# First tile's queries ahead of the attention loop, the other tiles' inside it, and score quads between the first keys and values

## The chip, the cores and the metric

One core of one Trainium2 chip runs the whole program. The metric is the device time of one execution in microseconds (us); lower is better. The core has five engines with queues of their own that work in order and wait for each other through semaphores: TensorE (PE), VectorE (DVE), ScalarE (ACT), GpSimd (POOL) and SyncE (SP), which issues the loads.

## What is computed

The program is one layer of a perceiver: quantised cross attention of 16 x 64 tokens over 1601 context vectors each, then retention, then a mixture of experts. Only the cross attention is touched by the change:

```python
# x (16, 64, 256), ctx (16, 1601, 256); 16 heads of 16
x = layernorm(x)
q = w8a8_linear(x, wq, bq)        # rows of x and of wq scaled to +-127 and rounded
k = ctx @ wk.T + bk
v = ctx @ wv.T + bv
scores = q k^T / 4 + mask
o = softmax(scores) v
x = x + w8a8_linear(o, wo, bo)
# then: retention over x, feed-forward with 16 experts, 4 of them picked
```

## The kernel before

The 1024 tokens are eight tiles of 128 rows, two batch elements in each. The context of an element comes in four column chunks (c = 0 to 3: 384, 384, 384 and 450 columns). POOL splits a chunk into a high and a low part (`split`, L182 and L184). From these PE makes keys (`keys`, L210, eight items an element: m = n // 4 is the half of the heads, c = n % 4 the chunk) and values (`values`, L221, seven items). ACT copies the keys' high part and the values out of the banks (`keys_high` L229, `values_out`), DVE the keys' low part (`keys_low`, L246), which frees the bank.

**The start** is a program block of its own. SP issues the loads, all weights first, then x in one piece, then context and masks. DVE quantises wq and wo together, PE turns them, and DVE then normalises, scales and rounds four tiles of x in step (`moments`, `normed`, `scaled`, `clipped`, `rounded`, L382 to L400). PE turns the rounded rows, projects them and turns the result back (L483, L489, L495), with ACT and DVE (`descaled`, L403) between. That is done for four tiles after keys and values item 1, and for the other four after item 7. POOL spreads a query into the masked layout that scores need (`spread`, L193 to L199). Keys and values of batch element 0 are made here too.

**The attention loop** is the second block. Ahead of it stand five score quads: `scores(0, 0, c)` for the four chunks and `scores(0, 1, 0)`. A quad is 12 matmuls into four banks (L705), and DVE adds the mask, takes the maximum and frees the four banks (`masked`, L929). ACT's exponential (L853) needs the maximum over all four chunks. Then come 16 slots per tile (u = 0 to 15; h = u // 4), unrolled for all eight tiles. PE's order in a slot is: two groups of turns of the probabilities (L726), keys of the next element, values (not in slots 0 and 8), two more groups of turns, one score quad, in some slots a front step, and the values product of the slot before (`pv`, L754 and L758). DVE's order is: copy of the second group of turns (L943), the keys' low part, `masked` of that slot's quad, and behind it, in some slots, token or front parts. ACT's is: attention output out, exponential, copies of turns, keys' high part, values out, copies of turns, front steps.

**Front steps** are the output projection and layer norm of the tile before: PE in slots 8, 10 and 14 (`front_pe`: turn L541, projection L545, turn L549), DVE in slots 4, 5, 11 and 13 (`front_dve`, from L578), POOL at h = 0 and 3. Slots 4 and 12 also have `tokens` (PE) and `tokens_out` (DVE).

Where the next item needs the bank of a step, PE waits for the step's eviction ahead of `keys`, as in L789 to L797:

## Time and profile before

| | us |
|---|---|
| Median of three runs | 1114.6 (1113.16 to 1117.05) |
| The profiled execution | 1115.77 |
| Its span, first to last instruction | 1114.0 |

| Engine | busy us | share | instructions |
|---|---|---|---|
| PE | 1048.9 | 94% | 11938 |
| DVE | 696.0 | 62% | 1849 |
| ACT | 626.2 | 56% | 1229 |
| POOL | 395.3 | 35% | 416 |

The program has three stages: the start up to 68.22 us, the attention loop up to about 788 us, then retention and experts. Shares are averages over all three. PEclk is the clock granted to PE, as a fraction of its upper level of 2.4 GHz; 0.50 is the lower level of 1.2 GHz. Ahead of PE's first matmul at 13.09 us the profile shows 1.00 throughout. A row of the timeline may merge instructions of one group: its duration is then from the first start to the last end. An arrow in brackets names what ended the idle time before the row.

### The profile page before, as it was taken

The numbers are of one execution on the slowest core, as the hardware profiler recorded it, in microseconds if no ns is written. First come the engines' busy times: TensorE is split into PE (matmuls) and PEld (weight loads), VectorE is DVE, ScalarE is ACT, GpSimd is POOL, SyncE is SP. The second block draws the span as 40 slices with busy tenths as digits, with TensorE's granted clock in tenths as the row PEclk, the third lists the DMA queues.
The fourth block names the chain that finished last, engine by engine and source line by source line (L and its number), as shares of the span: only waits on it lengthen the run. The fifth ranks groups of instructions, "written<-read, shape, count | busy, mean of one in ns | idle before, by whom it ended". The sixth has DMA issues, their size and how long they took to land. (4 is left out here: it accounts for less than half of the span.)

```text
span 1114.0 us, 30421 instructions
## 1 busy us (share of the span) xinstructions
PE 1048.9 (94%) x11938; PEld 915.0 (82%) x11938; DVE 696.0 (62%) x1849; ACT 626.2 (56%) x1229; POOL 395.3 (35%) x416
## 2 busy tenths in 40 slices
PE   3799999999999999999999999998889889999998
PEld 2679889898898888988889888896667778888887
DVE  6755666666766666666676666666567454555555
ACT  1546776767667777667777677776423232222322
POOL 5233252332523415234152341500325534444431
PEclk9869999999999999999999999999999699999999
DMA  5222130330303303023030330202200005333331
GB/s 169 56 75 65 28 90 4 88 81 16 91 15 83 76 16 95 16 77 81 16 91 16 80 77 16 67 2 70 63 2 2 1 3 133 114 117 99 108 122 57
DMA packets 37761, 69.01 MB, mean 62 GB/s; under 512 B 4848, under 2 KB 29168, under 8 KB 37632
## 3 DMA queue, kind: packets, MB, share of 16 engines
q1 hardware_dynamic: 37632, 67.23, 21.9%
q8 instruction: 88, 1.44, 0.5%
q14 instruction: 41, 0.34, 0.1%
HBM read 66.11 MB, written 1.11 MB: 60 GB/s over the span
## 5 line engine op out<-in xcount | busy, mean ns | idle before, releaser
L929 DVE CUSTOM_DVE_ANT_0 probs<-scores,mask 128x384 f32<-128x384 f32 (+1 forms) x384 | 200.5, 572 | 138.4 <-PE attn_out L705 77.0
L726 PE MATMUL turned<-ident_f,probs 128*128 128x128 f32 (+1 forms) x1664 | 235.0, 279 | 14.9 <-ACT probs_t L862 8.6
L853 ACT ACTIVATE probs<-probs,neg_max 128x1601 f32<-128x1601 f32 x128 | 208.4, 1629 | 13.9 <-DVE neg_max L937 13.8
L726 PEld LDWEIGHTS turned<-ident_f,probs 128*128 128x128 f32 (+1 forms) x1664 | 184.1, 141 | 29.7 <-ACT probs_t L862 9.5
L862 ACT ACTIVATE probs_t<-turned 128x512 f32<-128x512 f32 x376 | 167.4, 482 | 17.0 <-PE turned L726 17.0
L656 POOL TENSOR_TENSOR out_masked<-out_copied,group 128x512 f32<-128x512 f32 x32 | 33.3, 1041 | 289.6 <-ACT out_copied L869 289.6
L1263 PE MATMUL turned<-x_high,wgu_parts 128*128 128x512 f32 x400 | 127.7, 401 | 1.5 <-POOL wgu_parts L1042 0.9
L184 POOL TENSOR_TENSOR ctx_parts<-ctx_raw,ctx_parts 128x768 fp32r<-128x768 f32 x64 | 115.0, 1797 | 5.1
L943 DVE COPY probs_t<-turned 128x512 f32<-128x512 f32 x136 | 93.7, 689 | 18.1 <-PE turned L726 16.6
L1527 ACT ACTIVATE acts_high<-gated 128x512 fp32r<-128x512 f32 x50 | 31.6, 632 | 110.5 <-DVE gated L1416 102.2
L705 PE MATMUL scores<-keys_hi,queries 32*128 32x384 f32 (+1 forms) x768 | 87.5, 403 | 4.8 <-DVE neg_max_chunks L929 2.5
L1263 PEld LDWEIGHTS turned<-x_high,wgu_parts 128*128 128x128 f32 x400 | 72.9, 192 | 15.5 <-issue 1.2
L210 PE MATMUL kv_proj<-ctx_parts,w_kv 128*128 128x384 f32 x384 | 84.9, 357 | 0.5 <-DVE swo_b L363 0.5
L182 POOL CAST ctx_parts<-ctx_raw 128x768 fp32r<-128x768 f32 x64 | 54.8, 857 | 86.0 <-PE kv_proj L221 51.8
L221 PE MATMUL kv_proj<-w_kv,ctx_parts 128*128 128x256 f32 (+1 forms) x630 | 84.6, 282 | 0.0
L210 PE MATMUL chain<-ctx_parts,w_kv 128*128 128x384 f32 (+1 forms) x360 | 83.2, 366 | 0.0
L221 PEld LDWEIGHTS kv_proj<-w_kv,ctx_parts 128*128 128x128 f32 (+1 forms) x630 | 81.1, 181 | 1.8
L221 PE MATMUL chain<-w_kv,ctx_parts 128*128 128x256 f32 x618 | 82.5, 283 | 0.0
L705 PE MATMUL attn_out<-keys_hi,queries 32*128 32x384 f32 (+1 forms) x256 | 82.3, 401 | 0.0
L221 PEld LDWEIGHTS chain<-w_kv,ctx_parts 128*128 128x128 f32 x618 | 80.5, 189 | 0.1
L1263 PE MATMUL turned<-x_low,wgu_parts 128*128 128x512 f32 x200 | 79.8, 399 | 0.0
L929 DVE CUSTOM_DVE_ANT_0 probs<-attn_out,mask 128x384 f32<-128x384 f32 (+1 forms) x128 | 72.9, 570 | 0.0
(228 smaller groups left out, 1990.1 us busy)
## 6 DMA issues: line engine op xcount, KB each, us to landing
ctx_raw<-in_ctx_t SPq DMA_DIRECT2D x48, 384.0 KB, 3.3
mask<-in_mask SPq DMA_DIRECT2D x32, 400.2 KB, 6.4
ctx_raw<-in_ctx_t SPq DMA_DIRECT2D x16, 450.0 KB, 3.8
wgu<-in_w_gu SPq DMA_DIRECT2D x25, 256.0 KB, 3.8
combine_rows<-combine_rows SPq DMA_DIRECT2D x20, 256.0 KB, 3.7
wdn<-in_w_dn SPq DMA_DIRECT2D x25, 128.0 KB, 3.7
combine_rows<-combine_rows SPq DMA_DIRECT2D x4, 448.0 KB, 3.8
combine_rows<-combine_rows SPq DMA_DIRECT2D x4, 384.0 KB, 3.6
```

What stands on the lines that cost most here:

```text
L182: pool.tensor_copy(cx[c][:, 0], raw[c % 2][:, :, 0:CM[c]]).then_inc(s_hi, 1)
L184: pool.tensor_tensor(cx[c][:, 1], raw[c % 2][:, :, 0:CM[c]], cx[c][:, 0].bitcast(F32), ALU.subtract).then_inc(s_split, 1)
L210: mm = pe.matmul(bank[:, 0:CM[c]], w_kv[:, 0, h, a, m * P:(m + 1) * P], cx[c][:, z, a, :], start=(k == 0), stop=(k == 3 * KC - 1))
L221: mm = pe.matmul(bank[0:rows, C * h:C * (h + 1)], cx[c][:, z, a, at:at + rows], w_kv[:, 1, w, a, :], start=(k == 0), stop=(k == 3 * KC - 1))
L656: pool.tensor_tensor(om[:, :, :, :], oc[m][:, :, :, :], group[:, :].unsqueeze(1).unsqueeze(3).to_broadcast([P, 4, 2, N]), ALU.mult).then_i ...
L705: mm = pe.matmul(bank_4[j][:, 0:CM[c]], qb[s][r, m, z].rearrange("p h n -> p (h n)"), keys_part[r, m, cols], start=(k == 0), stop=(k == 2))
L726: mm = pe.transpose(bank_t[g % 2][0:rows, q * P:(q + 1) * P], sm[(u // 4) % 2][u % 4][:, lt * P:lt * P + rows], ident_f[:, :])
L853: act.activation(sm[m][j][:, :], sm[m][j][:, :], ACT.Exp, bias=nmin[:, m, j:j + 1], scale=-1.0, accum_out=sums[s][:, 4 * m + j:4 * m + j + ...
L862: act.activation(pt[u % 2][0:rows, 4 * g:4 * g + k, :], bank_t[g % 2][0:rows, 0:k * P].rearrange("p (t n) -> p t n", t=k), ACT.Copy).then_ ...
L929: dve.tensor_tensor_reduce(out=sm[m][j][:, CO[c]:CO[c] + CH[c]], in0=bank_4[j][:, 0:CH[c]], in1=mk[s][:, CO[c]:CO[c] + CH[c]], scale=-1.0, ...
L943: dve.tensor_copy(pt[u % 2][:, 4 * g:4 * g + 4, :], bank_t[g % 2][:, :].rearrange("p (t n) -> p t n", t=4)).then_inc(s_td, 1)
L1263: mm = pe.matmul(bank[:, :], wgu_p[b][:, w, g, a, :], x3[:, a, cols], start=(k == 0), stop=(k == 3 * KC - 1))
```

## The change

- The start's block goes; its work is written out as a `start()` of each engine in the loop's block. The loads are in an order of need: tile 0 of x, wq, the identity, wk, context chunk 0, wv, and so on; x of tiles 1 to 7 comes later.
- Only tile 0's queries are made ahead of the loop. ACT, no longer POOL, makes the high parts of weights and of the first element's context.
- wq and wo are quantised one after the other.
- Keys come in the order 0, 4, 1, 5, 2, 6, 3, 7, values into two banks in turn, and the five score quads stand between them; so do DVE's `masked` between its low parts.
- Queries of tile i + 1 are made in tile i of the loop: DVE part 0 in slot 9 of the tile before that, parts 1, 2, 3 behind `masked` in slots 0, 1 and 3; PE steps in slots 2, 3 and 6; ACT in slots 2 and 6; POOL at h = 3. `keys` of slots 3, 4 and 7 get a wait each.
- One set of small query tiles instead of four lanes; x is normalised in place in `o_all`.

```diff
+FIRST_KEYS = (0, 4, 1, 5, 2, 6, 3, 7)
@@ spread
+                if b % 2 == 0:
+                    pool.wait_ge(s_qset, b // 2 + 1)
@@ new helpers (k-loops and semaphore details of each as in the old start)
+            def query_pe(pe, t, step, bank):
+                if step == 0:
+                    pe.wait_ge(s_qi, t + 1)
+                    ...
+                        mm = pe.transpose(bank[:, :].bitcast(BF16)[:, k * P:(k + 1) * P], qxi[:, k * P:(k + 1) * P], ident_b[:, :])
+                elif step == 1:
+                    pe.wait_ge(s_qxit, t + 1)
+                    for k in range(KC):
+                        mm = pe.matmul(bank[:, 0:C], qxit[:, k, :], wq_qt[:, k, :], start=(k == 0), stop=(k == KC - 1))
+                else:
+                    pe.wait_ge(s_qtok, t + 1)
+                    ...
+                        mm = pe.transpose(bank[:, j * P:(j + 1) * P], o_all[:, t, j * P:(j + 1) * P], ident_f[:, :])
+                mm.then_inc(s_qf, 1)
+            def query_act(act, t, step, bank):
+                act.wait_ge(s_qf, 3 * t + step + 1)
+                ...
+                if step == 0:
+                    act.activation(qxit[:, :, :].rearrange("p k n -> p (k n)"), bank[:, :].bitcast(BF16)[:, 0:C], ACT.Copy).then_inc(s_qxit, 1)
+                else:
+                    for j in range(KC):
+                        ins = act.activation(qt_all[:, j, bass.ds(t * P, P)], bank[:, j * P:(j + 1) * P],
+                                             ACT.Identity, bias=bqd[:, j:j + 1], scale=swq[:, j:j + 1])
+                    ins.then_inc(s_qset, 1)
+            def query_dve(dve, t, part, bank=None):
+                ...
+                if part == 0:
+                    ...
+                    link(1, dve.bn_stats(qst[:, :], o))
+                    dve.bn_aggr(qmv[:, :], qst[:, :]).then_inc(s_qmv, 1)
+                elif part == 1:
+                    dve.wait_ge(s_qrs, t + 1)
+                    ...
+                    link(2, dve.tensor_scalar(o, o, qmv[:, 0:1], qrs[:, 1:2], ALU.subtract, ALU.mult))
+                    link(3, dve.tensor_reduce(qsc[:, 0:1], o, AX.X, ALU.max, apply_absolute_value=True))
+                    link(4, dve.tensor_scalar(qsc[:, 1:2], qsc[:, 0:1], 1.0 / 127.0, Q_EPS, ALU.mult, ALU.max))
+                    link(5, dve.reciprocal(qsc[:, 2:3], qsc[:, 1:2]))
+                elif part == 2:
+                    link(6, dve.tensor_scalar(o, o, qsc[:, 2:3], 127.0, ALU.mult, ALU.min))
+                    link(7, dve.tensor_scalar(o, o, -127.0, ROUND, ALU.max, ALU.add))
+                    dve.tensor_scalar(qxi[:, :], o, -ROUND, None, ALU.add).then_inc(s_qi, 1)
+                else:
+                    dve.wait_ge(s_qf, 3 * t + 2)
+                    ...
+                    dve.tensor_scalar(o, bank[:, 0:C], qsc[:, 1:2], None, ALU.mult).then_inc(s_qtok, 1)
@@ loop, POOL
+                        if h == 3 and i + 2 < TILES:
+                            query_pool(pool, i + 2)
@@ loop, PE
+                            if u == 3 and not last:
+                                pe.wait_ge(s_qxit, i + 2)
+                            if u == 4 and not last:
+                                pe.wait_ge(s_qtok, i + 2)
+                            if u == 7 and not last:
+                                pe.wait_ge(s_qset, i + 2)
                             keys(pe, 2 * i + (h + 2) // 2, 4 * (h % 2) + j, bank_v[u % 2])
 ...
+                        if u in (2, 3, 6) and not last:
+                            pe.wait_ge(s_vo, VN * (b + 1) + u % PAIRS)
+                            query_pe(pe, i + 1, {2: 0, 3: 1, 6: 2}[u], bank_v[(u + 1) % 2])
@@ loop, DVE
+                        if u in (0, 1, 3) and not last:
+                            query_dve(dve, i + 1, {0: 1, 1: 2, 3: 3}[u], bank_v[(u + 1) % 2])
+                        if u == 9 and i + 2 < TILES:
+                            query_dve(dve, i + 2, 0)
@@ start, PE
+                    weights_turned(0)
+                    query_pe(pe, 0, 0, bank_q)
+                    first_keys(0)
+                    ...
+                    query_pe(pe, 0, 1, bank_q)
+                    first_keys(4)
+                    query_pe(pe, 0, 2, bank_q)
+                    first_values(0)
+                    weights_turned(1)
+                    ...
+                    first_keys(1)
+                    first_values(1)
+                    pe.wait_ge(ev("w_copied"), 3)
+                    scores(0, 0, 0)
+                    first_keys(5)
+                    first_values(2)
+                    scores(0, 0, 1)
+                    first_keys(2)
+                    first_values(3)
+                    first_keys(6)
+                    scores(0, 0, 2)
+                    first_keys(3)
+                    first_values(4)
+                    scores(0, 0, 3)
+                    first_keys(7)
+                    first_values(5)
+                    first_values(6)
+                    scores(0, 1, 0)
@@ start, DVE (behind the quantised weights)
+                    low(0)
+                    low(4)
+                    ...
+                    low(1)
+                    masked(0, 0, 0)
+                    low(5)
+                    masked(0, 0, 1)
+                    low(2)
+                    low(6)
+                    masked(0, 0, 2)
+                    low(3)
+                    masked(0, 0, 3)
+                    low(7)
+                    query_dve(dve, 1, 0)
+                    masked(0, 1, 0)
@@ start, POOL (last lines)
+                    for c in range(2, NC4):
+                        pool.wait_ge(s_raw[c % 2], 32)
+                        split_low(pool, c, c)
+                    query_pool(pool, 1)
```

## Rows read from the trace of the kernel before

**Rows 1.** Busy time by stage: stretch, its length, busy us per engine, clock, DMA

```profile
0.00:13.09 13.09, 0.00 (x0) 0.00 (x1) 7.18 (x11) 0.00 (x0) 3.81 (x8) 1.00 0.71 226
13.09:24.60 11.51, 9.29 (x46) 7.89 (x46) 9.17 (x20) 3.04 (x4) 8.84 (x8) 1.00 0.28 86
30.30:50.87 20.57, 20.02 (x138) 17.28 (x138) 16.62 (x55) 12.45 (x31) 3.00 (x5) 0.93 0.17 47
53.10:68.22 15.12, 11.83 (x60) 7.17 (x60) 9.37 (x36) 1.77 (x3) 12.18 (x11) 0.52 0.45 130
68.22:74.37 6.15, 6.15 (x31) 5.29 (x31) 2.38 (x8) 3.99 (x7) 0.00 (x0) 0.50 0.04 16
68.22:788.00 719.78, 706.75 (x9355) 630.09 (x9356) 463.40 (x1388) 508.15 (x995) 236.23 (x237) 0.99 0.20 53
```

**Rows 2.** Timeline (start us, duration us, engine, line) of the last score quads

```profile
57.27 0.56 DVE L929 CUSTOM_DVE_ANT_0 probs<-scores,mask 128x384 f32<-128x384 f32 x1 [1.22 <-PE scores L705]
...
66.45 1.63 ACT L853 ACTIVATE probs<-probs,neg_max 128x1601 f32<-128x1601 f32 x1 [13.77 <-DVE neg_max L937]
...
68.22 1.97 PE L726 MATMUL turned<-ident_f,probs 128*128 128x128 f32 x8 [0.77 <-ACT probs L853]
```

**Rows 3.** Timeline of PE in the start: two keys items in a row

```profile
39.10 1.21 PE L210 MATMUL kv_proj<-ctx_parts,w_kv 128*128 128x384 f32 x6
...
41.59 1.22 PE L210 MATMUL turned<-ctx_parts,w_kv 128*128 128x384 f32 x6
```

**Rows 4.** DVE's groups (busy us, mean ns), 16 to 30 us, then 33.5 to 50

```profile
L387 DVE TENSOR_SCALAR q_xn<-o_all,q_mv,q_rstd 128x256 f32<-128x256 f32 x4 | 5.2, 1350 | 1.6 <-POOL q_rstd L320 1.6
...
L387 DVE TENSOR_SCALAR q_xn<-o_all,q_mv,q_rstd 128x256 f32<-128x256 f32 x4 | 1.8, 519 | 0.0
...
L403 DVE TENSOR_SCALAR q_tok<-scores,q_sc 128x256 f32<-128x256 f32 x3 | 1.3, 478 | 0.0
```

**Rows 5.** Timeline of PE, third tile: front steps and the product behind each

```profile
301.35 0.29 PE L541 MATMUL chain<-ident_b,o_int 128*128 128x128 bf16 x2
...
301.56 0.86 PE L754 MATMUL kv_proj<-probs_t,values 128*32 128x128 f32 x24
...
312.92 0.39 PE L545 MATMUL chain<-wo_qt,o_int_t 128*128 128x256 bf16 x2
...
313.24 0.86 PE L754 MATMUL kv_proj<-probs_t,values 128*32 128x128 f32 x24
...
337.37 0.44 PE L549 MATMUL chain<-ident_f,x_tile 128*128 128x128 f32 x2
...
337.74 0.86 PE L754 MATMUL kv_proj<-probs_t,values 128*32 128x128 f32 x24
```

**Rows 6.** Timeline of the third tile's slot 1 and, from 281.54, slot 5

```profile
257.05 1.04 POOL L656 TENSOR_TENSOR out_masked<-out_copied,group 128x512 f32<-128x512 f32 x1 [1.70 <-ACT out_copied L869]
...
257.74 0.69 DVE L943 COPY probs_t<-turned 128x512 f32<-128x512 f32 x1
...
258.24 0.73 POOL L661 TENSOR_TENSOR out_heads<-out_masked 128x256 f32<-128x256 f32 x1
...
260.52 0.45 PE L705 MATMUL scores<-keys_hi,queries 32*128 32x384 f32 x3
...
261.25 0.86 PE L754 MATMUL chain<-probs_t,values 128*32 128x128 f32 x24
...
281.54 0.89 DVE L578 TENSOR_TENSOR o_all<-o_all,bv 128x256 f32<-128x256 f32 x1
...
283.65 0.69 DVE L943 COPY probs_t<-turned 128x512 f32<-128x512 f32 x1 [0.17 <-DVE front_scales L581]
...
284.76 0.45 PE L705 MATMUL scores<-keys_hi,queries 32*128 32x384 f32 x3
```

**Rows 7.** Timeline of the third tile's slot 4

```profile
274.47 1.30 PE L210 MATMUL kv_proj<-ctx_parts,w_kv 128*128 128x384 f32 x6
...
274.88 0.69 DVE L943 COPY probs_t<-turned 128x512 f32<-128x512 f32 x1
```

More of the change, by code:

```diff
@@ L618, in perceiver_program, with query_pool @@
+            def query_pool(pool, t):
+                pool.wait_ge(s_qmv, t + 1)
+                hold(pool)
+                pool.tensor_scalar(qrs[:, 0:1], qmv[:, 1:2], LN_EPS, None, ALU.add).then_inc(s_qve, 1)
+                pool.wait_ge(s_qve, t + 1)
+                hold(pool)
+                pool.tensor_tensor(qrs[:, 1:2], qrs[:, 0:1], half_exp[:, 0:1], ALU.pow).then_inc(s_qrs, 1)
             blk = ph.enter_context(nc.Block())
+            bank_k = [bank_x, bank_t[0]]
+            bank_w = [bank_c, bank_t[1]]
@@ L628, in tile @@
                         load_mask(sp, 2 * i + 2 + s, s)
+                start()
                 for c in range(2, NC4):
@@ L677, in tile, with start @@
                                 split(pool, b + 2, c)
+                def start():
+                    pool.memset(half_exp[:, :], -0.5).then_inc(ev("consts_set"), 1)
+                    pool.memset(ones[:, :], 1.0).then_inc(ev("consts_set"), 1)
+                    pool.wait_ge(ev("consts_set"), 2)
+                    query_pool(pool, 0)
+                    for m, name in enumerate(("wk_loaded", "wv_loaded")):
+                        pool.wait_ge(ev(name), 16)
+                        pool.wait_ge(s_whi, m + 1)
+                        hold(pool)
+                        pool.tensor_tensor(w_kv[:, m, 1], w_raw[:, m], w_kv[:, m, 0].bitcast(F32), ALU.subtract).then_inc(s_wsp, 1)
+                        if m == 0:
+                            pool.wait_ge(s_raw[0], 16)
+                            split_low(pool, 0, 0)
+                    pool.wait_ge(s_raw[1], 16)
+                    split_low(pool, 1, 1)
+                    pool.wait_ge(ev("group_loaded"), 16)
+                    spread(pool, 0, 0)
+                    for c in range(2, NC4):
+                        pool.wait_ge(s_raw[c % 2], 32)
+                        split_low(pool, c, c)
+                    query_pool(pool, 1)
+                start()
                 for c in range(NC4):
@@ L697, in scores @@
                         pe.wait_ge(s_qb, 2 * i + h // 2 + 1)
[L698 removed]
+                    pe.wait_ge(s_klo, 4 * hs + c + 1 if hs > 1 else FIRST_KEYS.index(4 * hs + c) + 1)
                     cols = slice(CO[c], CO[c] + CM[c])
@@ L825, in _, with weights_turned, first_keys @@
-                scores(0, 1, 0)
+                def weights_turned(m):
+                    pe.wait_ge(ev("w_int_ready"), m + 1)
+                    tb = bank_wt[m][:, :].bitcast(BF16)
+                    for k in range(KC):
+                        for a in range(KC):
+                            mm = pe.transpose(tb[:, k * C + a * P:k * C + a * P + P], w_i[:, m, a, k * P:(k + 1) * P], ident_b[:, :])
+                    mm.then_inc(ev("w_turned"), 1)
+                def first_keys(n):
+                    p = FIRST_KEYS.index(n)
+                    if p == 0:
+                        pe.wait_ge(s_wsp, 1)
+                    if p > 1:
+                        pe.wait_ge(s_klo, p - 1)
+                    keys(pe, 0, n, bank_k[p % 2])
@@ L826, in _ @@
+                start()
                 tile(0, True, False)
@@ L981, in _ @@
+                start()
                 tile(0, True, False)
```

408 lines of the change are left out of this document (165 added, 243 removed).

## The prediction

> **What bounds the kernel now.** I read the page first, then busy time by stage, then the hand-overs of the start, then one stretch of the loop in order of time. The page says that TensorE (PE) is busy for 94% of the span. The stages say where that is untrue [rows 1]: from 68.22 to 788 us, the attention loop, PE works 706.75 of 719.78 us at a granted clock of 0.99, so every instruction added to PE there is paid in full. Ahead of it, 68.22 us go by in which PE is idle for the first 13.09 us, busy 9.29 of the next 11.51, idle again until 30.30 (VectorE, DVE, is normalising four query tiles in step), busy for 20.02 of 20.57, idle from 50.87 to 53.10, and then works 11.83 of 15.12 us at a clock of 0.52, about the lower level of 1.2 GHz. That last stretch is the five score quads: each needs its four banks emptied by DVE, and DVE in turn sat 1.22 us until PE's next quad [rows 2]. ScalarE (ACT) sat 13.77 us until the first maxima came, and PE's first turn of the loop starts at 68.22 [rows 2]. So the start has about 24 us of PE idle in it and another stretch at half clock; the loop has nearly none.
>
> **What the change removes.** (a) The normalisation of seven query tiles, the block boundary and the score handshake leave the start. (b) The five quads are put between first keys and first values, so that DVE empties banks while PE projects. I count PE's work in the new start at full clock. A keys-and-values pair takes 2.49 us (start of one keys item to the next, 39.10 to 41.59) [rows 3]; six full pairs, one pair with a half-size values item and one keys item make about 7.3 pairs, 18.1 us. A quad takes 0.73 us from its first matmul to the work behind it (260.52 to 261.25) [rows 6], five are 3.7 us. One query tile is 0.9 us (below), the two weight turns and the row of scales about 1.5 us: 24.2 us together.
>
> When can PE begin? Today the first weight turn is at 13.09 us [rows 1], after DVE did both weights; wq alone is half of that. DVE now starts on a single x tile and wq. I take 3.5 us until these are there, 4.3 us for wq, then the chain of one tile: normalising (0.52 us), the largest magnitude, scale, inverse, copy of the turned weight, clip and round, about 3.2 us with the waits between. The small steps are my estimate from the 0.52 us of a full pass [rows 4]. That is 11.0 us for the first query turn. If PE is at the lower level for its first 5 us, as it will be after so long an idle time, it loses 2.5 us; then 11.0 + 24.2 + 2.5 = 37.7 us. In order behind that come hand-overs that I find by walking through the queues: DVE's low parts wait for ACT's high parts, which wait in line behind context chunks (the fourth quad waits for the low part of keys 3 behind the third quad's masking): 2.5 us. After PE's last quad ACT still has to copy the last values and do one exponential of 1.63 us [rows 2] before the loop's first turn: 1.5 us of idle PE. Sum 41.7 us. One more thing is late next: GpSimd (POOL) takes query_pool of tile 1 ahead of the second batch element's split, and it can only run after DVE's statistics at the end of the start, so the first keys of the loop wait for a split of 2.5 us. I add 1.8 us for this and for loads that land later than I assume: **first turn at 43.5 us, 24.7 us earlier** (bounds 40.5 and 49: at the one end no hand-over stalls, at the other DVE and ACT take turns for every quad as now).
>
> (c) The loop's first slot. Now the clock is 0.50 for the whole of slot 0, 6.15 us [rows 1]; behind work without gaps longer than 1.5 us I expect PE to enter the loop at the upper level. Turns there run at half pace; at full clock I estimate the slot at 3.5 us, a gain of up to 2.6 us; as PE pauses just before it, I count half, **1.3 us** (0 to 2.6).
>
> **What it adds to the loop, per query tile, seven times.** The closest rows are the front steps of the kernel before, which have the same three shapes (a bf16 turn, a bf16 projection, an fp32 turn). From the start of each to the start of the values product behind it: 0.21 us, 0.32 us and 0.37 us [rows 5]. **PE's own work is 0.90 us.** Its waits:
> - Part 1 on DVE, issued in slot 0, runs in slot 1 where masking ends (257.74). The front's part 0 has the same form: a pass, a reduction and two small steps, from 281.54 until the copy of the turned probabilities starts at 283.65, 2.11 us, and scores began 1.11 us after that copy's start (284.76) [rows 6]. Put at 257.74 + 0.1 it lets the copy start at 259.95 and scores at 261.06 instead of 260.52: a stall of 0.5 us. A quicker pass brings it to nothing. I take **0.3 us** (0 to 0.9).
> - Part 2 (in slot 2) is three passes of at most 0.52 us each [rows 4]. The copy of slot 1 starts 2.78 us ahead of scores and needs only 1.11 us, so DVE has 1.67 us of room there [rows 6]: it hides 1.56 us. Nothing, and nothing for the shorter statistics in slot 9; with the room gone each would be a stall of its own length.
> - Part 3 is the one that I expect to hurt. It stands in DVE's queue behind the masking of slot 3's scores, whose last piece ends where the next copy starts, 274.88 [rows 7]; it takes 0.48 us [rows 4], so the token values are there at 275.5. Keys of slot 4 now start at 274.47 [rows 7] and wait for them (s_qtok), as they use the bank it reads. They will start 1.05 us late, of which 0.32 us is the projection already counted: **0.7 us** (0 to 1.0). Everything on PE stands behind it: values, turns 2 and 3 and scores of slot 4.
> - ACT's copy (slot 2) and its two affine passes (slot 6) stand at the end of its slot, where it idles today before the next one; nothing. POOL's two small steps and the load of x are far from anything; POOL's wait for s_qset in slot 8 ends in slot 7.
> Sum per tile 0.90 + 0.3 + 0.7 = 1.9 us, times seven **13.3 us** (0.9 and 2.8 us a tile: 6.3 to 19.6 us).
>
> **Sum.** The profiled execution took 1115.8 us for a span of 1114.0, 1.2 us above the median of three. 1115.8 - 24.7 - 1.3 + 13.3 = 1103.1 us. The last tile's loop part, the retention and the experts aren't touched. I forecast **1103 us**.
>
> **Where the Trainium skill bears on it.** The row: four normalising passes took 1350 ns each while POOL was splitting the context, and 519 ns with POOL mostly idle [rows 4]; and POOL works on the copied heads from 257.05 to 258.97, just where part 1 would run [rows 6]. The Trainium skill (SBUF — State Buffer, "SBUF: two separate sides") says that DVE and GpSimd share one port pair under an exclusive lock, so that the loser waits for the whole instruction. By that rule, the trace agrees. The same page's lock would make part 1 wait out both of POOL's instructions in each slot 1. That is a rival below.
> After the idle time that ends at 30.30 us the stage has a clock of 0.93, after the one that ends at 53.10, 0.52 [rows 1]. The Trainium skill (TensorE: Matmul & The Clock Gate, "Why this matters for your kernels") advises against long idle gaps between bursts of matmuls; by it, too, the denser start would stay at the upper level. With slot 0 wholly at full clock the sum would be 1101.8 us instead of 1103.1.
>
> **Rivals.**
> 1. *The hand-over of the tokens is hidden* and only PE's own work counts. For: DVE is busy 463 of 720 us in the loop [rows 1]. Against: its place behind the masking. 1115.8 - 26.0 + 6.3 = 1096 us.
> 2. *The port lock.* Part 1 waits out POOL until 258.97 and each of its passes takes up to 1.35 us: 0.9 us more a tile, 1103.1 + 6.3 = 1109 us.
> 3. *The start keeps its ping-pong.* In-order queues (low part behind high part behind context split behind masking) turn the interleave into lock-step; first turn at 52 us: 1115.8 - 16.2 + 13.3 = 1113 us, no change. The same holds if the change doesn't interleave as it says because a late load holds PE's first item.
> 4. *Slower*: DVE's in-order queue becomes the bound of slots 1, 4 and 5. Its place is slot 4: masking, then part 3, then (from tile 1 on) token and front parts, each of which PE waits for. The change loses once this costs more than 26.0 / 7 = 3.7 us a tile; PE's 0.90 leaves 2.8 us of stall. With stalls of 3.8 us it would be 1115.8 - 26.0 + 7 x 4.7 = 1123 us. Against: the front's parts, as long as these, cost PE little in the same loop, and DVE idles a third of it.
>
> **How the numbers follow.** Forecast 0.56 (own range 1099 to 1108), rival 1 0.18, rival 2 0.11, rival 3 0.09, rival 4 0.06. Eight in ten: from the lower part of rival 1 to 1111, past rival 2: 1094 to 1111 us. A measurement of this kernel tells about 0.3% (3.3 us) from no change, so faster means below 1111.3: forecast, rivals 1 and 2 nearly whole, 0.86; same 0.08; slower 0.06.
>
> **What would show each step.** PE's first turn of the loop near 43.5 us, and five quads in the start with keys and values between them. The period of a tile, from its first turn to the next tile's, 1.9 us longer than before; slots 3 and 4 together 1.05 us longer, slot 1 by 0.3 us. Slot 0 of the first tile at 3.5 to 4.9 us. Wrong would be a first turn after 49 us, keys in slot 4 that don't wait for DVE, or a period longer by over 3.7 us.

## The result, and the profile after

| | us |
|---|---|
| Before, median of four runs | 1115.81 (1113.16 to 1117.05) |
| After, median of four runs | 1102.29 (1098.37 to 1107.11) |
| Ratio after / before, 95% interval | 0.9883 (0.9851 to 0.9915) |
| The profiled execution of after | 1107.11 |
| Its span | 1105.3 |

The change makes the kernel 1.2% faster, 13.5 us; the forecast was 1103 us. The profiled execution is the slowest of the four, 8.7 us above the fastest; a second profile of the same program (after_again, below) shows that the start is one cause of such a spread.

From the page of after, the span and the engines' busy time, and the busy time by stage (stretch, length, busy us and instructions of PE, its weight loads, DVE, ACT and POOL, clock, DMA share, GB/s): the last idle time ahead of the loop, slot 0 of the first tile, the second tile, and from the loop's last slot to the end of the program, which is the same code in both kernels.

```profile
span 1105.3 us, 30512 instructions
...
PE 1045.7 (95%) x11938; PEld 911.0 (82%) x11938; DVE 697.5 (63%) x1854; ACT 632.6 (57%) x1235; POOL 395.8 (36%) x424
```
```profile
45.17:46.61 1.44, 0.00 (x0) 0.03 (x1) 1.31 (x5) 1.44 (x3) 1.29 (x3) 1.00 0.00 0
46.61:52.53 5.92, 4.94 (x31) 4.18 (x32) 2.00 (x6) 3.27 (x7) 4.27 (x4) 0.71 0.32 76
140.31:234.12 93.81, 92.34 (x1216) 81.96 (x1217) 62.89 (x191) 66.91 (x134) 33.72 (x36) 1.00 0.22 56
779.20:1105.30 326.10, 303.75 (x2318) 254.71 (x2307) 183.99 (x320) 96.52 (x188) 128.80 (x145) 0.95 0.24 70
```

The same two stretches of the kernel before, its second tile and the end:

```profile
159.62:251.85 92.23, 91.17 (x1210) 81.56 (x1211) 59.99 (x181) 65.61 (x131) 32.96 (x34) 1.00 0.22 57
790.43:1114.00 323.57, 299.31 (x2313) 251.34 (x2303) 184.18 (x320) 96.63 (x188) 128.24 (x145) 0.96 0.24 71
```

Three differences come out. PE's first turn of the loop is at 46.61 us, not 68.22 [rows 1]: 21.61 us earlier. Tiles 0 to 6 take 656.81 us (46.61 to 703.42) instead of 645.30 (68.22 to 713.52): 11.51 us more, 1.58 us a tile from the second tile on (93.81 - 92.23). The rest, the last tile and the untouched stages, took 1.4 us more; the end alone, 2.5 us more, and it lies between 319.2 and 326.7 us in the executions profiled, so this belongs to the execution and not to the change. -21.61 + 11.51 + 1.4 = -8.7 us, the difference of the spans (1114.0 to 1105.3). The comparison with before by profiles is thus smaller than the one by medians (13.5 us): the profiled execution of after is the slowest of its four. The second profile of the same program had its first turn at 42.16 us.

**The start.** After's timeline (start us, duration us, engine, line, operation, and what ended the idle time before it), up to the loop:

```profile
8.35 1.90 DVE L991 TENSOR_SCALAR w_int<-w_in 128x512 bf16<-128x512 f32 x1
...
10.18 1.37 DVE L423 TENSOR_SCALAR o_all<-o_all,q_mean_var,q_rstd 128x256 f32<-128x256 f32 x1
...
14.34 0.37 PE L384 MATMUL scores<-ident_b,q_int 128*128 128x128 bf16 x2 [3.42 <-DVE q_int L430]
...
20.71 0.43 DVE L991 TENSOR_SCALAR w_int<-w_in 128x512 bf16<-128x512 f32 x1
...
21.06 2.38 DVE L1015 TENSOR_SCALAR diag<-ident_f,w_scale 128x128 f32<-128x128 f32 x2
...
21.19 0.40 PE L715 MATMUL scores<-ident_b,w_int 128*128 128x128 bf16 x4 [1.12 <-DVE w_int L991]
...
21.68 1.67 POOL L209 TENSOR_TENSOR ctx_parts<-ctx_raw,ctx_parts 128x768 fp32r<-128x768 f32 x1
...
23.49 0.70 PE L745 MATMUL attn_out<-diag,ones 128*128 128x256 f32 x2 [1.90 <-DVE diag L1015]
...
45.02 0.22 POOL L439 TENSOR_SCALAR q_rstd<-q_mean_var 128x1 f32<-128x1 f32 x1 [9.59 <-DVE q_mean_var L419]
...
46.61 1.06 PE L604 MATMUL turned<-ident_f,probs 128*128 128x128 f32 x8 [1.44 <-ACT probs L797]
...
48.66 2.26 PE L237 MATMUL kv_proj<-ctx_parts,w_kv 128*128 128x384 f32 x6 [0.98 <-POOL ctx_parts L209]
```

Look at three places. The rounding pass L991 took 1.90 us at 8.35 and 0.43 us at 20.71: the same instruction, once beside POOL's split of the context (8.30 to 9.97) and once not. The pair that makes `diag` took 2.38 us, over POOL's split of 21.68 to 23.35; PE, which had just stood 1.12 us for the second weight, stood 1.90 us for the pair, and 24.02 to 28.22 us then ran at a clock of 0.59. And at the loop's entry PE stood 1.44 us for the exponential, ran one group of turns and stood 0.98 us more for a split that POOL could only begin after `query_pool(1)`, for which its queue had stood 9.59 us.

The five quads now lie between keys and values; their first matmuls are at 28.22, 31.61, 36.07, 40.04 and 44.37 us. Three of the five lines:

```profile
28.22 0.45 PE L583 MATMUL scores<-keys_hi,queries 32*128 32x384 f32 x3
...
40.04 0.47 PE L583 MATMUL scores<-keys_hi,queries 32*128 32x450 f32 x3 [0.33 <-DVE keys_lo L273]
...
44.37 0.44 PE L583 MATMUL scores<-keys_hi,queries 32*128 32x384 f32 x3
```

There is no more than 0.33 us of waiting in front of any.

**The loop.** After's third tile, slot 1, slot 3 (254.82 and 255.45) and slot 4:

```profile
240.00 0.51 DVE L423 TENSOR_SCALAR o_all<-o_all,q_mean_var,q_rstd 128x256 f32<-128x256 f32 x1
...
241.73 0.69 DVE L931 COPY probs_t<-turned 128x512 f32<-128x512 f32 x1 [0.17 <-DVE q_scales L426]
...
242.79 0.45 PE L583 MATMUL scores<-keys_hi,queries 32*128 32x384 f32 x3
...
254.82 0.58 ACT L264 ACTIVATE values<-kv_proj 128x512 f32<-128x512 f32 x1
...
255.45 0.39 PE L388 MATMUL kv_proj<-wq_qt,q_int_t 128*128 128x256 bf16 x2
...
256.89 0.55 DVE L917 CUSTOM_DVE_ANT_0 probs<-attn_out,mask 128x384 f32<-128x384 f32 x1
...
257.37 0.48 DVE L434 TENSOR_SCALAR o_all<-kv_proj,q_scales 128x256 f32<-128x256 f32 x1
...
257.99 1.30 PE L237 MATMUL kv_proj<-ctx_parts,w_kv 128*128 128x384 f32 x6 [0.27 <-DVE o_all L434]
```

Part 1's pass starts at 240.00 and the copy behind it at 241.73: 1.73 us, and scores follow with nothing lost. Part 3 stands behind the last piece of masking, and the bracket at 257.99 says that PE's keys of slot 4 wait for it. Slot lengths, as differences of PE's first turns of successive slots in the third tile:

| Slot | before | after | difference | forecast |
|---|---|---|---|---|
| 1 | 5.64 | 5.64 | 0 | +0.3 |
| 2 | 5.71 | 5.92 | +0.21 | +0.21 |
| 3 | 5.81 | 6.34 | +0.53 | with slot 4: |
| 4 | 6.90 | 7.40 | +0.50 | +1.05 |
| 6 | 5.73 | 6.08 | +0.35 | +0.37 |

They add up to 1.59 us.

### The profile page after: what moved, and what is told of

The parts are those of the page before. It is cut to its first block and busy times, and to the rows that moved or that the text cites. A ratio compares the mean times of both kernels' runs of the same rounds, so it can differ in the third digit from the quotient of the medians.

```text
span 1105.3 us, 30512 instructions
## 1 busy us (share of the span) xinstructions
PE 1045.7 (95%) x11938; PEld 911.0 (82%) x11938; DVE 697.5 (63%) x1854; ACT 632.6 (57%) x1235; POOL 395.8 (36%) x424
## 3 DMA queue, kind: packets, MB, share of 16 engines
q8 instruction: 88, 1.44, 0.5%
## 5 line engine op out<-in xcount | busy, mean ns | idle before, releaser
L931 DVE COPY probs_t<-turned 128x512 f32<-128x512 f32 x136 | 93.8, 690 | 17.5 <-PE turned L604 14.9
L237 PE MATMUL kv_proj<-ctx_parts,w_kv 128*128 128x384 f32 (+1 forms) x384 | 86.1, 361 | 2.8 <-DVE o_all L434 1.9
L583 PE MATMUL scores<-keys_hi,queries 32*128 32x384 f32 (+1 forms) x768 | 81.1, 392 | 0.3 <-DVE keys_lo L273 0.3
L248 PE MATMUL chain<-w_kv,ctx_parts 128*128 128x256 f32 (+1 forms) x582 | 77.1, 282 | 0.0
L203 POOL CAST ctx_parts<-ctx_raw 128x768 fp32r<-128x768 f32 (+1 forms) x60 | 51.4, 857 | 69.5 <-PE kv_proj L248 51.7
L248 PEld LDWEIGHTS chain<-w_kv,ctx_parts 128*128 128x128 f32 (+1 forms) x582 | 75.0, 188 | 0.0
```

The source lines that it names most:

```text
L203: pool.tensor_copy(cx[c][:, 0], raw[c % 2][:, :, 0:CM[c]]).then_inc(s_hi, 1)
L237: mm = pe.matmul(bank[:, 0:CM[c]], w_kv[:, 0, h, a, m * P:(m + 1) * P], cx[c][:, z, a, :], start=(k == 0), stop=(k == 3 * KC - 1))
L248: mm = pe.matmul(bank[0:rows, C * h:C * (h + 1)], cx[c][:, z, a, at:at + rows], w_kv[:, 1, w, a, :], start=(k == 0), stop=(k == 3 * KC - 1))
L583: mm = pe.matmul(bank_4[j][:, 0:CM[c]], qb[s][r, m, z].rearrange("p h n -> p (h n)"), keys_part[r, m, cols], start=(k == 0), stop=(k == 2))
L931: dve.tensor_copy(pt[u % 2][:, 4 * g:4 * g + 4, :], bank_t[g % 2][:, :].rearrange("p (t n) -> p t n", t=4)).then_inc(s_td, 1)
```

## The experiments

My theory after the result: the start's interleaving is where the gain is; the loop pays PE's own 0.9 us and a hand-over in slot 4 through DVE's queue; and the spread comes from DVE and POOL delaying each other in the start, with PE's clock falling behind the pauses. Each kernel is the changed one with one edit, unless it says otherwise. They ran in three groups on different chips (no_loop_queries, tok_on_act, early_stats, quads_behind; diag_on_act, pool_holds, tok_twice, combined; after_again, early_diag, combined_again), each with runs of before on its own chip, and ratios are to those. "First turn" is PE's first turn of the loop, "slots 0 and 1" are those of the first tile, all from the profiled execution; spread is from the fastest to the slowest run (before's own was 6.9, 3.9 and 8.3 us in eight or nine runs on the three chips, so a spread of four runs is weak evidence, and I lean on the profiles for the mechanism).

| Kernel | ratio (95%) | median us | spread | first turn | slots 0 and 1 | a tile |
|---|---|---|---|---|---|---|
| before | 1 | 1115.81 | 3.9 | 68.22 | 6.15, 5.64 | 92.2 |
| after | 0.9883 (0.9851 to 0.9915) | 1102.29 | 8.7 | 46.61 | 5.92, 6.55 | 93.8 |
| no_loop_queries | 0.9767 (0.9731 to 0.9803) | 1086.34 | 10.6 | 42.27 | 4.60, 5.62 | 92.2 |
| tok_on_act | 0.9829 (0.9812 to 0.9846) | 1095.25 | 4.0 | 42.13 | 4.59, 6.44 | 93.3 |
| early_stats | 0.9879 (0.9862 to 0.9895) | 1100.95 | 1.6 | 45.40 | 3.44, 6.27 | 93.8 |
| quads_behind | 0.9923 (0.9905 to 0.9941) | 1106.72 | 6.4 | 54.44 | 6.05, 6.28 | 93.8 |
| diag_on_act | 0.9879 (0.9858 to 0.9900) | 1104.05 | 7.0 | 44.33 | 6.04, 7.02 | 93.8 |
| pool_holds | one run | 1104.38 | | 42.46 | 6.08, 6.70 | 93.8 |
| tok_twice | one run | 1101.32 | | 42.11 | 4.60, 7.17 | 94.1 |
| combined | 0.9773 (0.9758 to 0.9787) | 1093.41 | 1.9 | 42.97 | 3.44, 6.26 | 93.4 |
| after_again | 0.9859 (0.9835 to 0.9884) | 1100.83 | 5.1 | 42.16 | 4.59, 7.22 | 93.8 |
| early_diag | 0.9836 (0.9811 to 0.9861) | 1097.53 | 3.4 | 42.31 | 3.44, 6.27 | 93.8 |
| combined_again | 0.9808 (0.9788 to 0.9827) | 1095.55 | 1.5 | 41.53 | 3.44, 6.27 | 93.3 |

**What the loop's queries cost: no_loop_queries.** All `query_...` calls of the loop and their waits are gone; POOL sets the queries of the other tiles to zero instead, so this kernel leaves out part of the layer.

```diff
-                        if u in (2, 3, 6) and not last:
-                            pe.wait_ge(s_vo, VN * (b + 1) + u % PAIRS)
-                            query_pe(pe, i + 1, {2: 0, 3: 1, 6: 2}[u], bank_v[(u + 1) % 2])
...
+                            pool.memset(qt_all[:, :, P:TILES * P], 0.0)
```

> The changed kernel with its query steps of tiles 1 to 7 left out of the loop (queries of these tiles are zeros, so its output is not the layer's). My theory: the queries cost the loop 1.58 us a tile (93.8 against 92.2 us), nothing else in it: the period goes back to 92.2 us for tiles 1 to 6, slots 2, 3, 4 and 6 to 5.71, 5.81, 6.90 and 5.73 us, and the time falls by 11 us against the changed kernel, to about 1091 us. Rival: the loop is slower for another cause (new positions in memory, a clock that falls now and then); then the period stays above 93 us.

A tile fell to 92.2 us, exactly that of the kernel before, and slots 2, 3, 4 and 6 to 5.70, 5.81, 6.89 and 5.71 us. So from the second tile on the 1.6 us a tile is all there is to the loop's price. The first tile pays more: its slots 0 and 1 take 10.22 us here, 12.47 in after and 11.81 in after_again. The time fell further than 11 us, by 16 us in the medians. The profiles show where: beside after_again, whose start is as quick (42.16 against 42.27), the execution is 16.3 us shorter, 13 us of it in the loop (11 for the queries, most of the rest in slots 0 and 1) and 3.3 us behind it, where the code is the same. Beside the slower profile of after, the start and the end add 4.3 and 6.9 us.

**The hand-over of slot 4: tok_on_act and tok_twice.** The first has ACT instead of DVE scale the projection; the second makes DVE do an extra pass of 128 columns ahead of part 3.

```diff
+                        if u == 3 and not last:
+                            query_tok(act, i + 1, bank_v[(u + 1) % 2])
...
-                        if u in (0, 1, 3) and not last:
-                            query_dve(dve, i + 1, {0: 1, 1: 2, 3: 3}[u], bank_v[(u + 1) % 2])
+                        if u in (0, 1) and not last:
+                            query_dve(dve, i + 1, {0: 1, 1: 2}[u], bank_v[(u + 1) % 2])
```

> The tokens' scaling (part 3) is done by ACT at the end of its slot 3 instead of by DVE behind the masking. Theory: keys of slot 4 wait for DVE's queue order; with ACT they start on time, slot 4 falls from 7.40 to about 6.9 us, slot 3 stays at 6.34 us, the period falls from 93.8 to 93.3 us and the time by 3.5 us. Rival: the stall is the bank's own turnaround, whoever empties it, or ACT gets late instead: slots 3 and 4 together stay within 0.1 us of 13.75 us.

```diff
+                    if t > 0:
+                        dve.tensor_scalar(spare[:, :], bank[:, 0:128], qsc[:, 1:2], None, ALU.mult)
                     dve.tensor_scalar(o, bank[:, 0:C], qsc[:, 1:2], None, ALU.mult).then_inc(s_qtok, 1)
```

> DVE does a second scaling pass of 128 of the 256 columns (about 0.3 us) ahead of part 3 in each of the seven tiles. Theory: keys of slot 4 wait for DVE one for one, so slot 4 grows from 7.40 to 7.7 us and the period from 93.8 to 94.1 us. Rival: there is slack behind DVE and the 0.5 us of slot 4 have another cause: slot 4 grows by less than 0.1 us.

The timeline of tok_on_act, third tile, slots 3 to 4, and that of tok_twice, same place:

```profile
248.50 0.39 PE L388 MATMUL kv_proj<-wq_qt,q_int_t 128*128 128x256 bf16 x2
...
248.99 0.47 ACT L410 ACTIVATE o_all<-kv_proj,q_scales 128x256 f32<-128x256 f32 x1
...
250.52 1.30 PE L237 MATMUL kv_proj<-ctx_parts,w_kv 128*128 128x384 f32 x6
```
```profile
252.73 0.35 DVE L436 TENSOR_SCALAR q_spare<-kv_proj,q_scales 128x128 bf16<-128x128 f32 x1
252.99 0.47 DVE L437 TENSOR_SCALAR o_all<-kv_proj,q_scales 128x256 f32<-128x256 f32 x1
```

On ACT the values are there at 249.46, a microsecond before the keys want them: no bracket at 250.52. Slot 4 is back at 6.88 to 6.91 us, a tile at 93.3 us. With the extra pass, which moved part 3 by 0.26 us (252.73 to 252.99), slot 4 went from 7.40 to 7.65 us, one for one. Taken away and lengthened, the wait answers both times with its full size, so slot 4's +0.50 us is shown to be DVE's part 3. Slot 3 kept its 6.34 us in both: 0.33 us of projection and a wait for `values_out` (254.82 + 0.58 in after, projection at 255.45), which puts values on the bank's path. I did not try to move that copy. Seven times 0.5 us are 3.5 us; the rest of tok_on_act's gain of 6 us in ratio (0.9883 to 0.9829) can't be put down to the edit, whose start was the quick one.

**The interleaving: quads_behind.** The first four quads and their masking go behind the keys and values.

```diff
+                    for c in range(NC4):
+                        scores(0, 0, c)
                     scores(0, 1, 0)
```

> Undoes one part: the five score quads of the start (and their masking) stand behind all first keys and values again. Theory: the quads take turns between PE and DVE, 3.2 us each when PE is at the lower clock, 2.7 us at the upper; the first turn moves from 46.6 to about 57 us, and PE's clock falls before the loop: 10 to 14 us of the time come from the interleaving alone. Rival: the start got shorter because seven tiles' queries left it, and interleaving adds little: first turn before 52 us.

Its timeline shows the old ping-pong back (DVE waits for PE's next quad, as in [rows 2]), and its busy time by stage the clock:

```profile
43.38 0.56 DVE L915 CUSTOM_DVE_ANT_0 probs<-scores,mask 128x384 f32<-128x384 f32 x1 [0.82 <-PE scores L583]
...
46.60 0.56 DVE L915 CUSTOM_DVE_ANT_0 probs<-scores,mask 128x384 f32<-128x384 f32 x1 [1.22 <-PE scores L583]
```
```profile
46.00:50.00 4.00, 3.45 (x21) 1.93 (x13) 2.07 (x9) 0.00 (x0) 3.03 (x3) 0.50 0.71 210
```

A quad takes 3.22 us (43.38 to 46.60), where PE needs 0.73 us for one in the loop, and the first turn is at 54.44 us, halfway between my 57 and the rival's bound of 52. Both profiles have the slow `diag` pair (2.38 us), so they compare, though the first query turn came 1.18 us earlier here (13.16 against 14.34): the interleaving is worth 7.8 us there (46.61 to 54.44), and 4.4 us by the medians (0.9923 against 0.9883, intervals that overlap a little). Beside early_stats below, with the same pair and a first query turn at 13.11, it is 9.0 us (45.40 to 54.44). Both are less than the 10 to 14 us that I had expected of it. The larger part of the start's gain is thus not the interleaving: even with quads behind, the first turn is 13.8 us earlier than before. That these 13.8 us are the seven tiles' queries and the block boundary is my reading; no run separates them from the new order of loads and ACT's part in the splits.

**The spread: early_stats, diag_on_act, pool_holds, early_diag.** The first moves the statistics of tile 1, for which POOL's queue stood, from behind `low(7)` to behind `low(2)`. The second has ACT make `diag`. The third has POOL hold its second weight part until the first query is rounded. early_diag is the first two together.

```diff
                     low(2)
+                    query_dve(dve, 1, 0)
                     low(6)
```

> DVE's statistics of tile 1 stand behind the low part of keys 2 instead of behind that of keys 7, so POOL can go on to the next element's split some 9 us earlier. Theory: the 0.98 us for which the first keys of the loop wait, the half clock behind it, and the late load of chunk 2 all come from POOL's queue standing at that wait: slot 0 falls from 5.92 to about 3.6 us, slot 1 from 6.55 to 5.7 us, together 3 us, first turn still at 46.6 us. Rival: the pause for the first exponential alone lowers the clock: slots 0 and 1 together fall by 1.5 us or less.

```diff
+                    act.wait_ge(s_wdve, 9)
+                    for a in range(KC):
+                        act.activation(diag[:, a], ident_f[:, :], ACT.Identity,
+                                       scale=w_s[:, KC + a:KC + a + 1]).then_inc(ev("diag_ready"), 1)
```

> The two diagonal products of the start are made by ACT behind its context chunk 2 instead of by DVE. In the changed kernel they take 2.38 us on DVE in some executions (0.61 us in others of the same start), since POOL's context split is running; PE then stands idle for 1.9 us, its clock falls, and the loop's first turn is at 46.6 instead of 42.2 us. Theory: this one race for the port that DVE and POOL share is the spread of the changed kernel (1098 to 1107 us); with ACT in its place every profile has the first turn at 42 to 43 us, and the median falls by 2 to 4 us against the changed kernel's 1102.3. Rival: ACT's own queue is late there, or another wait takes its place: first turn after 44.5 us.

```diff
                         pool.wait_ge(s_whi, m + 1)
+                        if m == 1:
+                            pool.wait_ge(s_qi, 1)
```

> POOL makes the low part of the value weights only after tile 0's rounded rows are ready. In the changed kernel DVE's rounding and normalising passes took 1.90 and 1.37 us where 0.43 and 0.41 us are their times alone. Theory: half of that is POOL's weight split; PE's first query turn comes at 12.2 to 12.6 us instead of 13.1 to 14.3 us, and the first turn of the loop by as much earlier. Rival: POOL's context split alone costs the same, first query turn at 13 us or later; or the value weights come late and PE waits for them at its first values item.

> Earlier statistics of tile 1 and the diagonal products on ACT, with the tokens' scaling left on DVE. Theory: with both pauses taken away the executions agree within 2 us; first turn at 42 to 44 us, slot 0 at 3.45 us, period 93.8 us, and the time is 4 us below the changed kernel's. Rival: as with the diagonal products alone, no gain beyond the earlier statistics' (ratio to the kernel before 0.988).

early_stats did what it should at the loop's entry. Its timeline has the 1.44 us, but the keys behind the first turns wait for nothing, and the stage has the full clock, where after's slot 0 had 0.71. So the rival, that the pause for the exponential alone lowers the clock, is refuted here:

```profile
45.40 1.06 PE L604 MATMUL turned<-ident_f,probs 128*128 128x128 f32 x8 [1.44 <-ACT probs L797]
...
46.22 1.30 PE L237 MATMUL kv_proj<-ctx_parts,w_kv 128*128 128x384 f32 x6
```
```profile
45.40:51.70 6.30, 6.30 (x53) 5.68 (x54) 4.56 (x16) 5.93 (x10) 3.80 (x4) 1.00 0.40 123
```

Slots 0 and 1 take 9.71 us together instead of 12.47 (3.44 and 6.27, where I had expected 3.6 and 5.7). The spread was 1.6 us. The median hardly moved: ratios of 0.9879 and 0.9883 lie well inside each other's intervals. The profiled start had the slow pair; whether that of its other executions had it too isn't recorded.

diag_on_act is the theory that fell. I had held DVE's pair responsible for the spread. With it on ACT, PE still stands 1.65 us for it; the stage of 24 to 28 us has the full clock, but the first turn is at 44.33 us and not at 42 to 43, the clock falls at the loop's entry, the ratio is that of after (0.9879) and the spread stayed at 7 us. The rows are from its timeline and its busy time by stage:

```profile
22.77 0.70 PE L745 MATMUL attn_out<-diag,ones 128*128 128x256 f32 x2 [1.65 <-ACT diag L877]
```
```profile
24.00:28.00 4.00, 4.00 (x36) 3.61 (x35) 1.81 (x6) 1.22 (x3) 0.11 (x1) 1.00 0.37 102
46.00:50.00 4.00, 3.66 (x19) 3.27 (x23) 0.74 (x2) 1.62 (x5) 2.65 (x3) 0.58 0.44 108
```

pool_holds went to the rival. I expected the first query turn at 12.2 to 12.6 us; it came at 13.47, since two other steps of wq's chain lost: the pair of scaling passes took 1.81 us instead of 0.81 beside POOL's first weight split, and the next pass met the context split. From its timeline:

```profile
7.86 1.68 POOL L209 TENSOR_TENSOR ctx_parts<-ctx_raw,ctx_parts 128x768 fp32r<-128x768 f32 x1
7.98 1.85 DVE L992 TENSOR_SCALAR w_in<-w_in 128x512 f32<-128x512 f32 x1
...
9.93 0.43 DVE L993 TENSOR_SCALAR w_int<-w_in 128x512 bf16<-128x512 f32 x1
```

The pass that needs 0.43 us elsewhere took 1.85: another pass lost, at the same price.

early_diag, the two edits that each close one pause, has a first turn of 42.31 us, slots of 3.44 and 6.27 us, and a ratio of 0.9836, 3.3 us below the changed kernel on the same chip; its spread of 3.4 us is more than the 2 us I had expected.

**All together: combined, combined_again, and the changed kernel again.** combined has all four edits.

> Tokens' scaling on ACT, the earlier statistics of tile 1, the diagonal products on ACT and POOL's held weight split, together on the changed kernel. Theory: they add up: first turn at 41 to 42 us, slot 0 at 3.5 us, period 93.3 us; 3.5 us from the loop, 2.7 us from slot 0, 3 us from the clock in the start and 1 us from the port: about 1092 us. Rival: they share one wait, so the sum is less than 6 us: 1096 us or more.

> The changed kernel once more, beside the two others on one chip. Its executions so far were spread over 8.7 us. Theory: two pauses decide, each with an accident in it: whether POOL's split gets the shared port before DVE's diagonal products, and whether PE's clock falls at the loop's first slot, where PE stops twice (1.44 and 0.98 us). Five executions are spread over 4 us or more again. Rival: the spread belongs to the chip, and all three kernels of this call show it.

> All four edits once more beside the changed kernel on the same chip: 0.989 to 0.992 of its time, executions within 2 us of each other. Rival: part of its lead was the other chip, and it is above 0.994.

combined took 1093.41 us, 2.3% less than before (0.9773), within 1.9 us from run to run; I had expected about 1092. Beside the changed kernel on one chip it is 1095.55 against 1100.83 us, a ratio of 0.9952: a lead of 5.3 us where I had expected 9 to 12, so the rival, that part of the lead was the other chip, has it. The changed kernel was spread over 5.1 us there, combined_again over 1.5, so that spread is not the chip's alone. The one profile of the changed kernel there had the quick start; whether its other executions had it too isn't recorded. It shows why that start is quick:

```profile
19.67 0.83 DVE L1015 TENSOR_SCALAR diag<-ident_f,w_scale 128x128 f32<-128x128 f32 x2
...
20.56 0.70 PE L745 MATMUL attn_out<-diag,ones 128*128 128x256 f32 x2 [0.21 <-DVE diag L1015]
```
```profile
24.00:28.00 4.00, 4.00 (x43) 3.37 (x40) 2.53 (x9) 1.79 (x4) 0.00 (x0) 1.00 0.38 102
```

Same program, same instructions. Two of DVE's early passes had lost to POOL (1.40 and 1.76 us) and not three (1.30, 1.90, 1.37), so the first query turn came 1.15 us earlier (13.19, not 14.34 us), and the pair was through at 20.50, ahead of POOL's split (21.63 us; 21.68 in the first profile); in the first profile the pair ended at 23.44, behind the split. PE stood nothing instead of 1.12 us for the second weight and 0.21 us instead of 1.90 for the pair, and the clock held, which with the pace of the first items (below) left PE's busy time 0.48 us shorter. 1.15 + 1.12 + 1.69 + 0.48 us are the 4.45 us by which the first turn came earlier, within rounding. One late microsecond early in the start had become four and a half.

## Why the prediction was right

The forecast of 1103 us against a median of 1102.29 us rests on three terms; each of them can be held against the traces.

**The first turn of the loop**: forecast 43.5 us, 24.7 us earlier; measured 46.61 and, in the second profile, 42.16 (21.6 and 26.1 us earlier). The forecast lies between the two, inside the bounds of 40.5 and 49. Its pieces were less good than their sum. In the second profile they are: first query turn 13.19 us (forecast 11.0), PE's busy time from there 27.00 (24.2 + 2.5), hand-overs 0.21 + 0.32 (2.5), the exponential 1.44 (1.5), and nothing for splits and loads (1.8), in sum 42.16. In the first: 14.34 + 27.48 of work, hand-overs of 1.12 + 1.90 + 0.33, and 1.44, in sum 46.61. The step that failed is the first query turn: 4.3 us for wq and 3.2 us for the rest of the chain counted DVE's passes at their undisturbed length. The row that speaks against that was before me: 1350 ns beside POOL, 519 ns without [rows 4]. In after, the round took 1.30 us, the rounding pass 1.90 and the normalising pass 1.37, against 0.43, 0.43 and 0.41 us undisturbed: 3.3 us. What paid it back in the second profile were the hand-overs and the 1.8 us for splits and loads. Nothing of the latter stands ahead of the first turn: the wait of 0.98 us (0.97 in the second profile) for the split comes behind it, in slot 0, where I had not booked it. In the first profile the hand-overs cost 3.35 us, more than the 2.5, and only the 1.8 us paid something back.

The 2.5 us for PE at the lower level behind the first idle time had the right size, though the granted clock does not show it: it reads 1.00 there, yet PE's first items go at little more than half their later pace. From after_again, its timeline and its busy time by stage:

```profile
13.32 2.26 PE L237 MATMUL kv_proj<-ctx_parts,w_kv 128*128 128x384 f32 x6
...
21.09 1.32 PE L237 MATMUL kv_proj<-ctx_parts,w_kv 128*128 128x384 f32 x6
```
```profile
13.19:19.96 6.77, 6.77 (x31) 6.26 (x31) 3.18 (x9) 2.98 (x6) 2.22 (x2) 1.00 0.92 278
```

The same keys item takes 2.26 us and then 1.32, and PE's busy time up to the loop is 27.00 us where I had counted 24.2 at the full clock, 2.8 us more.

The Trainium skill (SBUF — State Buffer, "SBUF: two separate sides") says of the port pair that GpSimd shares with some kinds of DVE instruction that it is locked for a whole instruction, and that the one that comes second is blocked until then. The trace agrees: a pass of 0.43 us became one of 1.85 to 1.90 beside a split of 1.67 or 1.68 us, and the `diag` pair grew from 0.83 to 2.38 us, about one split. It agrees in slot 1 of the loop as well, where little was left to wait for (below).

**Slot 0**: forecast -1.3 us (0 to 2.6). The profiles gave -0.23 (5.92 against 6.15 us) and -1.56 (4.59). I had argued with a clock that falls or does not fall behind the pause ahead of the loop, and counted half. Both happen: 5.92 us at a clock of 0.71, or 4.59. What I had not seen is slot 1 of this one tile: there part 1 does delay PE, which waited for the copy of the turned probabilities

```profile
57.24 0.32 PE L604 MATMUL turned<-ident_f,probs 128*65 128x128 f32 x1 [0.71 <-DVE probs_t L931]
```

and the slot takes 6.3 to 7.2 us instead of 5.62 without queries. How much depends on POOL. In the five profiles without a split beside part 1's first pass (quads_behind, early_stats, early_diag, combined, combined_again) it took 0.41 us and PE's wait was 0.41 to 0.43; in the other six it took 0.62 to 1.41 us, and PE's wait was 0.60 to 1.38. From the timeline of after_again, whose slot 1 took 7.22 us at the full clock:

```profile
48.38 1.70 POOL L209 TENSOR_TENSOR ctx_parts<-ctx_raw,ctx_parts 128x768 fp32r<-128x768 f32 x1
...
48.82 1.41 DVE L423 TENSOR_SCALAR o_all<-o_all,q_mean_var,q_rstd 128x256 f32<-128x256 f32 x1
...
52.13 0.33 PE L604 MATMUL turned<-ident_f,probs 128*65 128x128 f32 x1 [1.38 <-DVE probs_t L931]
```

So the 1.3 us did not come: slots 0 and 1 together took 12.47 us in after and 11.81 in after_again, against 11.79 before. Moving tile 1's part 1 ahead of the loop wasn't tried.

**The loop**: forecast 1.9 us a tile, 13.3 us in all; measured 1.58 and, with the first tile, 11.51 us (10.97 in the second profile). PE's own 0.90 us is right (slots 2 and 6: 0.56 of 0.58 forecast). Slots 3 and 4 are right as a sum, +1.03 us against 1.05, and tok_on_act and tok_twice show that slot 4's half is the mechanism named. But slot 3 carries 0.2 us of it, the wait for `values_out`, which I had not seen. The term that was mis-sized is part 1: 0.3 us forecast, 0 measured from the second tile on. I had taken the front's 2.11 us for it; its pass took 0.51 us and not the 0.89 of L578, and the copy came after 1.73 us, soon enough. POOL's work in slot 1 cost that pass 0.10 us. POOL in the third tile:

```profile
239.31 1.04 POOL L509 TENSOR_TENSOR out_masked<-out_copied,group 128x512 f32<-128x512 f32 x1 [1.68 <-ACT out_copied L813]
```

POOL's product ends at 240.35, the pass that started at 240.00 ends at 240.51, 0.16 us behind it, and it takes 0.50 or 0.51 us in each of the six tiles, where 0.41 is its time alone. The same gap stands behind a split: 50.23 against 50.08 us in the rows of after_again above, and 11.55 against 11.40 us in the start of after. In all profiles, each such pass of the loop that ran into a POOL instruction ended 0.14 to 0.16 us behind it; where it started early against the product (419.44 against 419.05 us, fifth tile of combined) it took 0.80 us. So DVE waits for POOL in slot 1 too, but little of the product is left. The reduction behind the pass took 0.42 us beside POOL's second product, as long as without POOL (early_stats).

**The rivals.** The hidden hand-over (1) is refuted by slot 4's bracket. DVE waiting out POOL (2) is real in the start and in slot 1 of the loop, the place that I had given it, but of both products only the rest of the first is waited for: 0.10 us of DVE's time and none of PE's, not 0.9 us a tile. Only the first tile, where POOL splits context in slot 1, pays for it in PE's time, 0.2 to 1.0 us more. The ping-pong (3) is what quads_behind brings back; with it the kernel is still faster than before. The slower case (4) needed 3.7 us a tile; 1.6 came.

The forecast came within 0.7 us of the median, and part of that is luck: the two profiled starts lie 4.45 us apart on either side of it, and the last tile with the untouched stages took 401.9 us in one execution and 398.5 in the other.

What stays open: why the first DVE pass wins or loses against POOL from one execution to the next, which I did not trace back to the arrival of a load; and 3.4 us of spread in early_diag against 1.5 in combined_again, which pool_holds' edit or tok_on_act's may explain.

## What to carry to other kernels

Work that has no place among a serial start can go into a loop bound by one engine at little more than that engine's own time, if the result it hands over does not stand last in the queue of another engine: put it on the engine whose queue is empty then, as ACT's was in slot 4. Behind an interleaving, ask next which queue stands at a wait that could be served earlier: one move of two small DVE instructions took out a pause of 0.98 us and, with it, the falls of the clock behind it and the split that part 1 had met in slot 1 (slots 0 and 1 from 12.5 to 9.7 us). And before comparing two profiles to a microsecond, look whether the same program has two starts; compare like with like, or medians.

## What the hardware showed that I had not expected

- **A race with two outcomes.** The same program had its first turn at 42.2 and at 46.6 us, by which of DVE's passes met a split of POOL: early ones cost 1.15 us, and the `diag` pair (0.83 or 2.38 us) another 1.69 us of PE's idle time. An edit in the start can seem to gain or lose 4 us by such meetings alone. Removing one (pool_holds, diag_on_act) moved it elsewhere or left the spread.
- **Short pauses in a row.** No pause at the loop's entry is longer than 1.44 us, yet behind 1.44 us and 0.98 us, with one group of turns between them, slot 0 took 5.92 us at a clock of 0.71 in after, and 6.04 and 6.08 us in diag_on_act and pool_holds. With the same two pauses tok_on_act, tok_twice, no_loop_queries and after_again took 4.59 or 4.60 us; of tok_on_act the stage reads

```profile
42.13:46.72 4.59, 3.62 (x31) 2.93 (x32) 1.92 (x6) 3.17 (x7) 4.28 (x4) 1.00 0.31 85
```

  Where the second pause was gone (early_stats, early_diag, combined, combined_again) slot 0 took 3.44 us four times out of four. So the two pauses made a fall possible, not certain; the one alone did not cause it in any profile. The start has the same picture: behind two pauses, 1.12 to 1.24 us and 1.90 us, the clock from 24 to 28 us was 0.57 (after), 0.70 (early_stats) and 0.72 (quads_behind); behind the single one of 1.65 us in diag_on_act it was 1.00.
